# A new order of the steps on all engines of a two-layer gated attention and mixture-of-experts kernel

### What is the reference?

```python
def _L0_xattn_ref(h1, h2, mask, Wq, Wk, Wv):          # A: one head of 256, masked
    E = jnp.where(mask == 0, -1e10, Q @ K.T)
    return softmax(E / 16) @ V
def _L0_ffn_ref(x, ...):                              # B: 4 dense experts, 256 -> 512 -> 256, gated
    hid = relu(x @ ew1 + eb1)
    return sum_e dense_w[:, e] * (hid[e] @ ew2[e] + eb2[e])
def _L1_xattn_ref(visual_tokens, ...):                # C: 8 heads of 32, then a KAN layer
    base = silu(x2) @ base_w.T
    spl = splines @ scaled_sw.reshape(D_MODEL, -1).T
def _L1_ffn_ref(src, ...):
    src = src + _moa(layer_norm(src), ...)            # D: top-2 of 8 attention heads, relative positions
    return src + _moe_ffn(layer_norm(src), ...)       # F: 16 experts of 128, top-2 gates
```

### Which lines change?

The lists of TensorE, ScalarE, VectorE and GpSimd are put into another order. Each list has the same steps as before, the steps' code and their waits are unchanged, and the counts of the semaphores follow the lists. The SyncE list and the order in which inputs are loaded are the same.

```diff
--- before.py
+++ after.py
@@ -92,58 +92,57 @@
 ORDER = {
     "PE": """
         keys_a fold_a a_turn/0 values_a a_turn/1 a_scores/0 a_scores/1 a_probs/0 a_probs/1 a_values/0 a_values/1
-        values_c b_turn/0 keys_c b_gate/0 b_turn/1 b_depth_hidden/0 up:0/0 b_depth/0 b_gate/1 b_depth_hidden/1 up:1/0
-        b_depth/1 down:0/0 b_columns/0 up:2/0 b_bias/0 b_columns/1 up:0/1 up:1/1 down:1/0 up:3/0 down:2/0 down:3/0
-        up:2/1 up:3/1 c_turn/0 down:0/1 b_bias/1 c_query/0 down:1/1 c_scores:0/0 c_scores:1/0 down:2/1 c_probs:0/0
-        c_scores:2/0 c_scores:3/0 c_probs:1/0 down:3/1 c_residual/0 c_probs:2/0 c_values:0/0 c_values:1/0 c_probs:3/0
-        c_turn/1 c_values:2/0 c_values:3/0 c_query/1 c_result/0 c_scores:0/1 c_scores:1/1 c_residual/1 kan_turn/0
-        c_probs:0/1 c_scores:2/1 c_probs:1/1 c_scores:3/1 c_values:0/1 c_values:1/1 c_probs:2/1 kan_idle:0/1
-        kan_base/0 c_values:2/1 c_probs:3/1 kan_mm:0/0 c_values:3/1 kan_mm_lower:0/0 c_result/1 kan_mm:1/0
-        kan_mm_lower:1/0 kan_turn/1 kan_idle:0/0 kan_idle:1/1 kan_idle:1/0 d_turn/0 kan_base/1 d_values_gate/0
-        d_keys/0 d_query:0/0 d_query:1/0 d_one_hot/0 kan_mm:0/1 kan_mm_lower:0/1 kan_mm:1/1 kan_mm_lower:1/1
-        d_picked/0 d_columns/0 d_rel:0/0 d_rel:1/0 d_turn/1 d_values_gate/1 d_keys/1 d_query:0/1 d_query:1/1
-        d_one_hot/1 d_columns/1 d_scores/0 scores_idle:0/0 d_picked/1 d_probs:0/0 d_probs:1/0 d_rel:0/1 d_rel:1/1
-        d_values:0/0 d_values:1/0 heads_idle:0/0 d_scores/1 scores_idle:0/1 d_heads:0/0 d_heads:1/0 d_sum:0/0
-        d_sum:1/0 d_probs:0/1 d_probs:1/1 d_values:0/1 d_values:1/1 heads_idle:0/1 f_turn/0 f_gate/0 f_up:0/0
-        d_heads:0/1 d_heads:1/1 d_sum:0/1 f_columns/0 f_down:0/0 f_bias/0 d_sum:1/1 f_up:1/0 f_down:1/0 f_turn/1
-        f_up:2/0 f_gate/1 f_up:0/1 f_up:1/1 f_columns/1 f_up:2/1 f_bias/1 f_down:0/1 f_down:1/1 f_down:2/0 f_down:3/0
-        f_down:2/1 f_down:3/1 f_up:3/1 f_down:4/1 f_down:5/1 f_down:4/0 f_up:3/0 f_down:6/1 f_down:5/0 f_down:7/1
-        f_down:6/0 f_down:8/1 f_down:7/0 f_down:8/0
+        values_c b_turn/0 keys_c b_gate/0 b_depth_hidden/0 b_turn/1 up:0/0 b_gate/1 b_depth/0 b_depth_hidden/1 up:1/0
+        up:2/0 b_depth/1 b_columns/0 down:0/0 up:0/1 b_bias/0 up:1/1 down:1/0 up:3/0 b_columns/1 down:2/0 down:3/0
+        down:0/1 b_bias/1 up:2/1 c_turn/0 down:1/1 c_query/0 up:3/1 c_scores:0/0 c_scores:1/0 down:2/1 c_scores:2/0
+        c_probs:0/0 down:3/1 c_probs:1/0 c_scores:3/0 c_values:0/0 c_probs:2/0 c_values:1/0 c_residual/0 c_turn/1
+        c_values:2/0 c_probs:3/0 c_query/1 c_values:3/0 c_result/0 c_scores:0/1 c_scores:1/1 kan_idle:0/0 c_probs:0/1
+        kan_turn/0 c_scores:2/1 c_probs:1/1 c_values:0/1 c_scores:3/1 c_probs:2/1 kan_base/0 c_values:1/1 c_values:2/1
+        c_probs:3/1 c_residual/1 kan_mm:0/0 c_values:3/1 kan_mm_lower:0/0 c_result/1 kan_mm:1/0 kan_mm_lower:1/0
+        kan_idle:1/0 kan_turn/1 kan_idle:0/1 kan_idle:1/1 d_turn/0 kan_base/1 d_values_gate/0 d_keys/0 d_query:0/0
+        d_query:1/0 kan_mm:0/1 kan_mm_lower:0/1 d_one_hot/0 kan_mm:1/1 kan_mm_lower:1/1 d_picked/0 d_rel:0/0 d_rel:1/0
+        d_turn/1 d_values_gate/1 d_keys/1 d_query:0/1 d_query:1/1 d_one_hot/1 d_columns/0 d_scores/0 scores_idle:0/0
+        d_picked/1 d_probs:0/0 d_probs:1/0 d_rel:0/1 d_rel:1/1 d_values:0/0 d_values:1/0 d_scores/1 heads_idle:0/0
+        scores_idle:0/1 d_heads:0/0 d_heads:1/0 d_sum:0/0 d_sum:1/0 d_probs:0/1 d_columns/1 d_probs:1/1 d_values:0/1
+        d_values:1/1 heads_idle:0/1 f_turn/0 f_gate/0 f_up:0/0 f_up:1/0 d_heads:0/1 f_columns/0 f_down:0/0 d_sum:0/1
+        d_heads:1/1 f_up:2/0 f_bias/0 d_sum:1/1 f_down:1/0 f_down:2/0 f_up:3/0 f_turn/1 f_down:3/0 f_gate/1 f_up:0/1
+        f_up:1/1 f_columns/1 f_down:0/1 f_bias/1 f_down:4/0 f_down:1/1 f_up:2/1 f_down:2/1 f_down:5/0 f_down:3/1
+        f_down:4/1 f_up:3/1 f_down:5/1 f_down:6/0 f_down:6/1 f_down:7/0 f_down:7/1 f_down:8/1 f_down:8/0
     """,
     "ACT": """
-        keys_a fold_a a_turn/0 a_turn/1 gate_tanh values_a a_scores/0 a_scores/1 a_probs/0 a_probs/1 b_turn/0
-        b_spread/0 b_turn/1 b_depth_hidden/0 up:0/0 b_depth_hidden/1 keys_c b_spread/1 up:1/0 up:2/0 up:0/1 up:1/1
-        up:3/0 c_turn/0 up:2/1 halve_base c_query/0 c_scores:0/0 c_scores:1/0 up:3/1 c_scores:2/0 c_probs:1/0
-        c_scores:3/0 c_probs:3/0 c_turn/1 c_result/0 c_query/1 c_scores:0/1 kan_turn/0 c_scores:1/1 kan_distance:0/0
+        keys_a fold_a a_turn/0 gate_tanh a_turn/1 values_a a_scores/0 a_scores/1 a_probs/0 a_probs/1 b_turn/0
+        b_depth_hidden/0 b_turn/1 up:0/0 b_spread/0 b_depth_hidden/1 keys_c b_spread/1 up:1/0 up:2/0 up:0/1 up:1/1
+        up:3/0 up:2/1 c_turn/0 halve_base c_query/0 up:3/1 c_scores:0/0 c_scores:1/0 c_scores:2/0 c_probs:1/0
+        c_scores:3/0 c_turn/1 c_probs:3/0 c_query/1 c_result/0 c_scores:0/1 c_scores:1/1 kan_turn/0 kan_distance:0/0
         c_probs:1/1 c_scores:2/1 kan_silu/0 kan_squares:0/0 c_scores:3/1 kan_distance:1/0 c_probs:3/1 kan_squares:1/0
-        c_result/1 kan_turn/1 kan_silu/1 kan_distance:0/1 d_turn/0 kan_distance:1/1 kan_squares:0/1 kan_squares:1/1
-        d_keys/0 d_gates/0 d_one_hot/0 d_picked/0 d_columns/0 d_rel/0 d_turn/1 d_gates/1 d_keys/1 d_one_hot/1
-        d_scores:0/0 d_scores:1/0 d_picked/1 d_probs/0 d_rel/1 d_spread:0/0 d_spread:1/0 d_heads/0 d_scores:0/1
-        d_scores:1/1 d_columns/1 d_probs/1 d_spread:0/1 f_turn/0 d_spread:1/1 d_heads/1 f_spread/0 f_up:0/0 f_up:1/0
-        f_turn/1 f_up:2/0 f_spread/1 f_up:0/1 f_up:1/1 f_up:2/1 f_up:3/1 f_up:3/0
+        c_result/1 kan_turn/1 kan_silu/1 kan_distance:0/1 d_turn/0 kan_distance:1/1 kan_squares:0/1 d_keys/0
+        kan_squares:1/1 d_gates/0 d_one_hot/0 d_picked/0 d_rel/0 d_turn/1 d_keys/1 d_gates/1 d_one_hot/1 d_scores:0/0
+        d_scores:1/0 d_picked/1 d_columns/0 d_probs/0 d_rel/1 d_spread:0/0 d_spread:1/0 d_heads/0 d_scores:0/1
+        d_scores:1/1 d_columns/1 d_probs/1 f_turn/0 d_spread:0/1 d_spread:1/1 f_spread/0 f_up:0/0 d_heads/1 f_up:1/0
+        f_up:2/0 f_turn/1 f_spread/1 f_up:3/0 f_up:0/1 f_up:1/1 f_up:2/1 f_up:3/1
     """,
     "DVE": """
-        iota a_stats/0 keys_a a_stats/1 a_norm/0 a_norm/1 fold_a a_mask/1 a_mask/0 a_scores/0 a_scores/1 a_factor/0
-        a_factor/1 a_values/0 b_stats/0 a_values/1 b_norm/0 b_stats/1 b_norm/1 values_c b_gate/0 b_best/0 b_gate/1
-        b_depth/0 b_best/1 b_spread/0 b_depth/1 down:0/0 b_columns/0 b_spread/1 spline_less:0 spline_less:1
-        spline_upper:0 b_bias/0 spline_lower:0 spline_lower:1 spline_upper:1 spline_less:2 spline_less:3
-        spline_lower:2 spline_upper:2 down:1/0 down:2/0 spline_lower:3 b_columns/1 down:3/0 c_stats/0 c_norm/0
-        down:0/1 b_bias/1 spline_upper:3 down:1/1 c_scores:0/0 c_scores:1/0 c_probs:0/0 down:2/1 c_scores:2/0
-        c_scores:3/0 down:3/1 c_stats/1 c_probs:2/0 c_norm/1 kan_sum/0 kan_stats/0 c_scores:0/1 kan_norm/0
-        c_scores:1/1 kan_turn/0 c_probs:0/1 c_scores:2/1 kan_within:0/0 c_scores:3/1 kan_silu/0 c_probs:2/1
-        kan_spline:0/0 kan_within:1/0 kan_lower:0/0 kan_spline:1/0 kan_lower:1/0 kan_sum/1 kan_stats/1 kan_norm/1
-        src_stats/0 kan_turn/1 moa_norm/0 kan_silu/1 d_turn/0 kan_within:0/1 src_norm/0 d_values_gate/0 kan_within:1/1
-        d_best/0 kan_spline:0/1 d_one_hot/0 kan_lower:0/1 kan_spline:1/1 kan_lower:1/1 d_pick:0/0 d_pick:1/0 d_gates/0
-        src_stats/1 moa_norm/1 d_rel/0 d_turn/1 d_values_gate/1 d_best/1 d_one_hot/1 d_gates/1 d_pick:0/1 d_pick:1/1
-        d_scores:0/0 d_scores:1/0 d_probs/0 src_norm/1 d_rel/1 d_factors/0 d_spread:0/0 d_spread:1/0 d_heads/0
-        d_scores:0/1 d_scores:1/1 d_out/0 d_probs/1 ff_stats/0 d_factors/1 ff_norm/0 f_base/0 f_turn/0 d_spread:0/1
-        d_spread:1/1 f_gate/0 f_best/0 f_spread/0 d_heads/1 f_columns/0 f_bias/0 d_out/1 ff_stats/1 ff_norm/1 f_base/1
-        f_turn/1 f_gate/1 f_best/1 f_spread/1 f_down:0/0 f_down:1/0 f_columns/1 f_bias/1 f_down:0/1 f_down:1/1
-        f_down:2/0 f_down:3/0 f_down:2/1 f_down:3/1 f_down:4/1 f_down:5/1 f_down:4/0 f_down:6/1 f_down:5/0 f_down:7/1
-        f_down:6/0 f_down:8/1 f_down:7/0 f_down:8/0
+        keys_a a_stats/0 a_norm/0 a_stats/1 a_norm/1 fold_a a_mask/1 a_mask/0 a_scores/0 a_scores/1 iota a_factor/0
+        a_factor/1 a_values/0 b_stats/0 b_norm/0 a_values/1 b_stats/1 b_norm/1 values_c b_gate/0 b_depth/0 b_best/0
+        b_spread/0 b_gate/1 b_best/1 down:0/0 b_columns/0 spline_less:0 spline_less:1 spline_lower:0 b_bias/0
+        spline_upper:0 spline_upper:1 spline_less:2 b_depth/1 spline_upper:2 b_spread/1 spline_less:3 spline_lower:1
+        spline_lower:2 down:1/0 spline_lower:3 b_columns/1 down:2/0 down:3/0 c_stats/0 down:0/1 b_bias/1
+        spline_upper:3 c_norm/0 down:1/1 c_scores:0/0 c_scores:1/0 c_scores:2/0 c_probs:0/0 down:2/1 down:3/1
+        c_stats/1 c_scores:3/0 c_norm/1 c_probs:2/0 kan_sum/0 c_scores:0/1 kan_stats/0 c_scores:1/1 kan_norm/0
+        c_probs:0/1 kan_turn/0 c_scores:2/1 kan_within:0/0 c_scores:3/1 kan_silu/0 c_probs:2/1 kan_spline:0/0
```

(12 more changed lines are left out.)

### What did one profiled run look like?

The page is one execution under the profiler, slowest core; times in us unless marked ns, Lnnn a source line. Parts: engine busy times, 40 slices in busy tenths (PEclk is TensorE's granted clock), DMA queues, the critical chain, the costliest instruction groups (busy, mean ns, idle before and its releaser), DMA issues.

```text
span 173.0 us, 2664 instructions; the slowest of 8 cores (169.4 to 173.0 us)
## 1 busy us (share of the span) xinstructions
PE 158.3 (92%) x900; PEld 124.9 (72%) x900; DVE 106.0 (61%) x320; ACT 65.8 (38%) x207; POOL 10.4 (6%) x23
## 2 busy tenths in 40 slices
PE   0869799999999997899999999899988999999992
PEld 0558489889997775447787586558777779989990
DVE  4053564599253455589867997693648624829764
ACT  2002603965205373398317501317336404612220
POOL 5020020000010001100011001000001001000000
PEclk9999999999999999999999999999999999999999
DMA  5899999997001798400000000110200000000001
GB/s 129 229 275 298 221 350 357 291 366 286 2 4 17 242 271 286 158 0 0 4 2 0 0 0 0 60 38 29 67 8 4 2 0 0 0 4 0 0 0 61
DMA packets 5988, 17.55 MB, mean 101 GB/s; under 512 B 692, under 2 KB 2776, under 8 KB 5592
## 3 DMA queue, kind: packets, MB, share of 16 engines
q1 hardware_dynamic: 5256, 16.61, 32.0%
q10 hardware_dynamic: 720, 0.79, 1.5%
HBM read 16.61 MB, written 0.78 MB: 101 GB/s over the span
## 4 chain that ended last, share of the span: by engine, by line
PE 83%; DVE 7%; DMA 4%; ACT 3%; issue 2%; ACTq 1%; DVEq 0%
PE psum L508 76%; DMA x_loaded<-in_x_in 4%; PE psum L677 3%; PE psum L533 2%; DVE residual_rows_tile L1438 1%; DVE room_late_tile L1409 1%; ACT room_probs_tile L966 1%; PE psum L797 1%; ACT room_late_tile L1048 1%; ACT normed_columns_tile L886 1%; PE psum L778 1%; DVE bn_stats_tile L1096 1%; DVE room_probs_tile L1152 1%; ACTq L1062 0%; DVE neg_max_tile L1154 0%
## 5 line engine op out<-in xcount | busy, mean ns | idle before, releaser
L508 PE MATMUL psum<-normed_columns_tile,w_slot 128*128 128x128 f32 x256 | 31.2, 277 | 0.0
L508 PEld LDWEIGHTS psum<-normed_columns_tile,w_slot 128*128 128x128 f32 x256 | 30.0, 192 | 0.9 <-issue 0.7
L508 PE MATMUL psum<-w_slot,hidden_columns_tile 128*128 128x256 f32 x128 | 30.1, 382 | 0.4 <-DVE residual_rows_tile L1438 0.4
L944 ACT ACTIVATE hidden_columns_tile<-psum,packed_weights 128x128 f32<-128x128 f32 x64 | 18.4, 370 | 28.4 <-PE psum L508 28.3
L508 PEld LDWEIGHTS psum<-w_slot,hidden_columns_tile 128*128 128x128 f32 x128 | 23.4, 190 | 4.5 <-issue 1.8
L1438 DVE SCALAR_TENSOR_TENSOR residual_rows_tile<-psum,gates_tile,residual_rows_tile 128x256 f32<-128x256 f32 x30 | 13.9, 482 | 3.8 <-PE psum L508 3.1
L508 PE MATMUL psum<-spline_weights,room_late_tile 128*128 128x256 f32 x64 | 14.7, 382 | 0.1
L487 POOL TENSOR_TENSOR rstd_tile<-rstd_tile,minus_half 128x1 f32<-128x1 f32 (+1 forms) x12 | 7.0, 586 | 121.1 <-DVE rstd_tile L1103 121.1
L508 PEld LDWEIGHTS psum<-spline_weights,room_late_tile 128*128 128x128 f32 x64 | 11.8, 190 | 2.0 <-issue 0.5
L508 PE MATMUL psum<-packed_weights,normed_columns_tile 128*128 128x512 f32 (+3 forms) x40 | 10.7, 393 | 1.2 <-ACT normed_columns_tile L886 1.2
L1261 DVE SCALAR_TENSOR_TENSOR x_tile<-psum,gates_tile,x_tile 128x256 f32<-128x256 f32 x8 | 3.9, 482 | 11.8 <-PE psum L508 11.8
(11 more groups left out here) (178 smaller groups left out, 231.0 us busy)
## 6 DMA issues: line engine op xcount, KB each, us to landing
w_slot<-in_units SPq DMA_DIRECT2D x16, 512.0 KB, 9.0
packed_weights<-in_packed SPq DMA_DIRECT2D x1, 2711.5 KB, 25.6
spline_weights<-in_spline_w SPq DMA_DIRECT2D x2, 1024.0 KB, 19.5
packed_weights<-in_packed SPq DMA_DIRECT2D x3, 256.0 KB, 7.2
packed_weights<-in_packed SPq DMA_DIRECT2D x1, 512.0 KB, 11.7
rel_rows<-room_late_tile SPq DMA_DIRECT2D x2, 255.0 KB, 3.3
ctx_columns<-in_ctx_t ACTq DMA_DIRECT2D x2, 128.0 KB, 3.6
packed_weights<-in_packed SPq DMA_DIRECT2D x2, 128.0 KB, 3.4
```

The costliest lines, as they stand in the source:

```text
L508: return pe.matmul(o, a, b, start=start, stop=stop)
L944: last = nc.scalar.activation(HID[t][n % 2][:, h, :], hidden(t, n)[:, h, :], ACT.Relu, bias=bias[:, h:h + 1])
```

### What were the times without the change?

| what | value |
|---|---|
| time, median of 3 runs | 173.62 us (173.22 to 174.4) |
| the profiled execution's own time | 174.7 us |
| its span, slowest core (core 6) | 173.0 us |
| spans of the 8 cores | 169.4 to 173.0 us |
| granted TensorE clock, all cores | 0.996 to 1.000 |
| PE (TensorE matmul) busy | 158.3 us (92%), 900 instructions |
| DVE (VectorE) busy | 106.0 us (61%) |
| ACT (ScalarE) busy | 65.8 us (38%) |
| POOL (GpSimd) busy | 10.4 us (6%) |
| chain that ended last, share of the span on PE / DVE / DMA / ACT | 83% / 7% / 4% / 3% |

### What was expected?

TensorE, busy 92% of the span, was taken to bound the kernel. Terms of 1.0, 0.65, 0.5 and 0.3 us summed to 2.45, cut to 1.8 for new waits and late weights: 171.8 us, range 169.9 to 173.7.

### Did it help?

The edit hardly moved the run time (+0.36%).

| | before | after |
|---|---|---|
| time, median of 41 executions of each | 174.16 us | 174.88 us |
| ratio, 95% interval | 1 | 1.0036 (1.0020 to 1.0051) |
| span of the slowest core in the profile | 173.0 us (core 6) | 173.1 us (core 3) |
| spans of the 8 cores | 169.4 to 173.0 us | 169.9 to 173.1 us |

The kernel became slower by 0.36%, some 0.6 us. That lies within 1% of before, and the prediction's 171.8 us (169.9 to 173.7) was missed.

A forecast was written before the change was run, and what follows sets the result against it.

The forecast's parts named there:

- Keys evicted ahead of the statistics: Kernel start: keys_a ahead of a_stats/0 in VectorE's list brings the keys 1.3 us earlier on this core; put at 1.0 us.
- as the prediction had feared: Kernel start: the gain from the earlier keys may meet weights that have not landed; part of cutting 2.45 to 1.8 us.
- A filler moved into a hole of TensorE: Third block: kan_idle:0/0 fills the hole before c_probs:0/1, c_residual/1 leaves it; 1.03 us filler replaced by 0.38 us work, 0.65 gained.
- c_values:3/0 as cover for the query's eviction: Between c_query/1 and c_scores:0/1: c_values:3/0 covers the eviction for which TensorE waited 0.5 us.
- An earlier end of VectorE's adds: Kernel end: the two tiles' last f_down steps alternate, so VectorE's last adds begin a little earlier; 0.3 us.
- The danger that the prediction named: Second block: b_depth/1 and b_spread/1 behind spline_less:2; late spline load delays tile 1's gates, about 176 us; slower by over 1%: 0.07.

### Why was the prediction wrong?

**Main cause: a step that the prediction passed over.** The change moves `clear_keys`, GpSimd's memset of 128x2048 float32, from the head of the kernel to a place behind b_power/0. There it runs side by side with VectorE's norm of block B's first tile, which then takes 1.86 us instead of 0.41, ending with the memset; TensorE waits 1.45 us for that norm on every core. With that one step put back at the head, the changed kernel took 173.69 us, a ratio of 0.9948 (0.9914 to 0.9982) to the kernel before instead of 1.0036. With that one step moved in the kernel before, VectorE's norm took 1.86 us as well, and the stretch around it, from block B's first statistics to block D's, grew by 1.45 us on all eight cores; the time of the slowest core rose by 0.6 us (0 to 1.25). The prediction costed steps in the lists of TensorE and VectorE, and put GpSimd's list at nothing without a word on it: that is the step that failed. Without it the new order is a gain, but of 0.5% where the prediction had 1.8 us or 1%. The warning stood in the trace before: the cast of 16 columns that took 1.74 us beside the same memset.

The Trainium skill says in "SBUF — State Buffer", section "Who interferes with whom", that GpSimd and those VectorE operations that use two ports at once, which `cast` and `tensor_scalar` can, take one shared pair of SBUF ports as an exclusive lock, and that the one that comes second blocks "until the first finishes" (section "Summary: rules for kernel authors"). The traces agree: a cast and a tensor_scalar, begun 0.08 to 0.09 us behind the memset, both ended within 0.15 us of the memset's end, whatever their own size, and the memset took its 1.80 us either way. That it is this lock, and not something else that the two engines share, no run here shows.

**Keys evicted ahead of the statistics, forecast at 1.0 us: right in kind, too large.** The prediction took this from the slowest core, where TensorE waited 1.9 us for the keys, and cut 1.3 us to 1.0. On the eight cores before, the wait was 0.6 to 1.9 us; after, it was 0.6 on seven. On the eighth, core 2, TensorE stood 1.1 us for weights instead, as the prediction had feared. With this part alone in the kernel before, the median of all executions was 174.25 us against 174.74, and the mean span of the eight cores 170.2 against 171.1. By the traces of six kernels, three with each order, the step gives 0.8 us on cores where the next matmuls (fold_a) ran at the upper clock level and took 1.97 us, and 0.6 where they ran at the lower one and took 3.75. Whether an earlier fold_a also meets the lower level more often (17 of 24 cores against 12) stays open.

**A filler moved into a hole of TensorE, forecast at 0.65 us: wrong.** A filler is a group of matmuls whose result nobody reads. The forecast took the gap ahead of c_probs:0/1 as free, and the filler as costing its 1.03 us where it had stood. But kan_turn/0, a transposition that heads the KAN block's chain through all three engines, stood in that gap, and the new order has it behind c_probs:0/1. With only TensorE's steps there put as in the kernel after, kan_turn/0 came 1.07 us later, the first matmuls on the splines 0.84 later, and the same stretch, from block B's statistics to block D's, lost 0.83 us. No run separates the filler's share from that of kan_turn/0's new place. In the kernel after TensorE waits 0.4 us for the silu where the filler had stood. With the whole new order, and clear_keys at the head, the stretch took 67.76 us against 67.67.

**c_values:3/0 as cover for the query's eviction, forecast at 0.5 us: the wait moved.** The step was to give TensorE work while ScalarE evicts the query. TensorE no longer waits for `query_columns_tile`; it waits 0.5 us for `result_columns_tile`, which ScalarE evicts behind it.

**An earlier end of VectorE's adds, forecast at 0.3 us: absent.** Rows of core 7 after:

```profile
164.80 3.62 PE L507 MATMUL psum<-w_slot,hidden_columns_tile 128*128 128x256 f32 x16
165.06 1.14 ACT L943 ACTIVATE hidden_columns_tile<-psum,packed_weights 128x128 f32<-128x128 f32 x4 [4.10 <-PE psum L507]
165.94 3.61 DVE L1437 SCALAR_TENSOR_TENSOR residual_rows_tile<-psum,gates_tile,residual_rows_tile 128x256 f32<-128x256 f32 x8 [0.34 <-PE psum L507]
```

VectorE's idle time ahead of the last run of adds fell from 1.43 us to 0.34, but the run begins 6.9 us before the end of the span (172.8 less 165.94), as it did before (173.0 less 166.23, 6.8). The stretch from block F's first statistics to the end grew by 0.2 us.

**The sum.** Start 0.6 to 0.8 us gained, the norm 1.45 lost, the rest of the new order 0.1 to 0.2 lost where the last three terms together were to gain 1.45: 0.8 to 1.0 us slower by the stretches, where 0.6 (0.35 to 0.9) was measured. The danger that the prediction named, a late load of the spline weights that holds up block B's second tile, didn't come: TensorE shows no such wait.

### What carries over to other kernels?

Read a change of order engine by engine, and cost the engine that seems idle too: ask of every step that moved what runs beside it now. Look in the trace for an instruction that takes several times its usual duration and ends with an instruction of another engine; such a pair is harmless only where it stands off the path, and a schedule worked out from single durations doesn't see it. A gap of TensorE is not free space if the step behind it heads a chain through other engines, and to judge such a step compare stretches between fixed points: the one around the norm agreed here to 0.02 us between the cores of a kernel, where the spans of these cores lay 1.6 to 5.5 us apart.

### What did the runs show that was not expected?

- A cast of 128x16 took 1.74 us beside GpSimd's memset of 1.81 us and 0.16 to 0.17 us alone; a tensor_scalar of 128x256 took 1.86 and 0.41. The delay is what is left of the other's run, not a share of one's own work.
- TensorE's clock rose either ahead of fold_a, or in its last part or behind it, for kernels and cores alike: eight matmuls of fold_a took 1.97 to 2.00 or 3.42 to 3.75 us, and b_stats/0 came 1.8 to 1.9 us apart on average. In four of the six profiles the slowest of the eight cores was one with the late rise; in the other two it was an early one that lost over 2 us where the band of relative positions comes back from HBM, as core 3 of the kernel after did.
